# Slot table of a routed feed-forward layer: rank counts in shared step 1, one-hot tables per pick, table products between the down products

## The edit

The rank counts on TensorE move from shared step 4 to step 1, and on VectorE the pick of the groups and experts, the tile ranges and the slots stand earlier among the shared products. `tile_of` and `lane_of` become fp32, and each one-hot of one pick is made by one `tensor_scalar` compare against the number of its partition; the compare of the tile also multiplies by the token's number. Instead of 16 wide operations and 16 products there are 128 small ones. `HOT_ORDER` names the tiles of `lane_hot` in the order in which their place in memory comes free: the first eight are made once six of the eight shared gate and up products are done, the others after all eight. The 64 table products are split in two halves of 32, ahead of the down products of steps 6 and 7. `add_to_x(1)` stands behind the second one-hot tile, `add_to_x(2)` behind the eighth, and the products of steps 6 and 7 behind the fifth and ninth.

```diff
-RANK_STEP = 4
-HOT_TILES = 4
+RANK_STEP = 1
+TABLE_PARTS = {6: (0, 8), 7: (8, 16)}
+
+HOT_ORDER = (0, 1, 2, 3, 4, 5, 8, 13, 6, 7, 9, 10, 11, 12, 14, 15)
+HOT_EARLY = 8
...
-    tile_of, lane_of = (sb(n, [P, T, 8], FP16) for n in ("tile_of", "lane_of"))
+    tile_of, lane_of = (sb(n, [P, T, 8]) for n in ("tile_of", "lane_of"))
...
-            def slot_table():
-
-                for n in range(N_PICKS):
-                    if n % TOP_EXPERTS == 0:
-                        pe.wait_ge(hot_ready, n // TOP_EXPERTS + 1)
-                    last = nc.tensor.matmul(table_bank[:, 0:ROUTED_TILES], lane_hot[:, n, :], tile_hot[:, n, :],
-                                            start=(n == 0), stop=(n == N_PICKS - 1))
+            def slot_table(first, end):
+
+                for place in range(first, end):
+                    pe.wait_ge(hot_ready, place + 1)
+                    for k in range(TOP_EXPERTS):
+                        n = HOT_ORDER[place] * TOP_EXPERTS + k
+                        last = nc.tensor.matmul(table_bank[:, 0:ROUTED_TILES], lane_hot[:, n, :], tile_hot[:, n, :],
+                                                start=(place == 0 and k == 0),
+                                                stop=(place == T - 1 and k == TOP_EXPERTS - 1))
                 last.then_inc(table_done, 1)
...
                 if m == RANK_STEP:
                     slot_ranks()
+                if m in TABLE_PARTS:
+                    slot_table(*TABLE_PARTS[m])
                 shared_down(m)
-            slot_table()
...
-            def one_hots():
-
-                for t in range(0, T, HOT_TILES):
...
-                    nc.vector.tensor_tensor(tile_hot[:, rows, :].rearrange("p (t k) i -> p t k i", k=TOP_EXPERTS),
-                                            ids(tile_ids, ROUTED_TILES), spread(tile_of, ROUTED_TILES),
-                                            ALU.is_equal).then_inc(tile_hit, 1)
-                    nc.vector.tensor_tensor(lane_hot[:, rows, :].rearrange("p (t k) l -> p t k l", k=TOP_EXPERTS),
-                                            ids(lanes, P), spread(lane_of, P), ALU.is_equal)
...
-                        nc.vector.tensor_scalar_mul(tile_hot[:, rows, :], tile_hot[:, rows, :], token_ids[:, u:u + 1])\
-                          .then_inc(hot_ready, 1)
+            def one_hots(t):
+
+                for k in range(TOP_EXPERTS):
+                    n = t * TOP_EXPERTS + k
+                    nc.vector.tensor_scalar(lane_hot[:, n, :], lanes[:, :], lane_of[:, t, k:k + 1], None, ALU.is_equal)
+                    last = nc.vector.tensor_scalar(tile_hot[:, n, :], tile_ids[:, :], tile_of[:, t, k:k + 1],
+                                                   token_ids[:, t:t + 1], ALU.is_equal, ALU.mult)
+                last.then_inc(hot_ready, 1)
...
             group_scores()
-            shared_product(0)
             dve.wait_ge(order_done, 1)
             pick_group(0)
+            shared_product(0)
+            pick_group(1)
             shared_product(1)
-            pick_group(1)
             drop_groups()
+            best_experts()
             shared_product(2)
-            best_experts()
             take_out()
             shared_product(3)
             add_to_x(0)
             expert_weights()
+            tile_ranges()
             shared_product(4)
+            slots()
             shared_product(5)
-            add_to_x(1)
-            tile_ranges()
-            shared_product(6)
-            slots()
-            shared_product(7)
-            add_to_x(2)
-            dve.wait_ge(gu_done, SHARED_STEPS)
-            one_hots()
+            dve.wait_ge(gu_done, SHARED_STEPS - 2)
+            for place, t in enumerate(HOT_ORDER):
+                if place == HOT_EARLY:
+                    dve.wait_ge(gu_done, SHARED_STEPS)
+                one_hots(t)
+                if place == 1:
+                    add_to_x(1)
+                if place in (4, 8):
+                    shared_product(6 if place == 4 else 7)
+                if place == HOT_EARLY - 1:
+                    add_to_x(2)
             tile_experts()
             add_to_x(3)
```

More of the change, by code:

```diff
@@ L535, in moe_phase @@
         staged = [sem(f"staged{i}") for i in range(LATE_STAGES)]
-        ranks_done, tile_hit, hot_ready, table_done, offsets_ready, table_ready = map(sem, (
-            "ranks_done", "tile_hit", "hot_ready", "table_done", "offsets_ready", "table_ready"))
+        ranks_done, hot_ready, table_done, offsets_ready, table_ready = map(sem, (
+            "ranks_done", "hot_ready", "table_done", "offsets_ready", "table_ready"))
         gathered = [sem(f"gathered{i}") for i in range(ROW_SLOTS // 2)]
@@ L944, in slots @@
                                                         slot_best[:, :, :], ALU.mult, ALU.add))
-            def one_hots():
-                for t in range(0, T, HOT_TILES):
[L949 to L956, removed]
-                    nc.vector.tensor_tensor(tile_hot[:, rows, :].rearrange("p (t k) i -> p t k i", k=TOP_EXPERTS),
-                                            ids(tile_ids, ROUTED_TILES), spread(tile_of, ROUTED_TILES),
-                                            ALU.is_equal).then_inc(tile_hit, 1)
-                    nc.vector.tensor_tensor(lane_hot[:, rows, :].rearrange("p (t k) l -> p t k l", k=TOP_EXPERTS),
-                                            ids(lanes, P), spread(lane_of, P), ALU.is_equal)
-                    dve.wait_ge(tile_hit, t // HOT_TILES + 1)
-                    for u in range(t, t + HOT_TILES):
-                        rows = slice(u * TOP_EXPERTS, (u + 1) * TOP_EXPERTS)
-                        nc.vector.tensor_scalar_mul(tile_hot[:, rows, :], tile_hot[:, rows, :], token_ids[:, u:u + 1])\
-                          .then_inc(hot_ready, 1)
+            def one_hots(t):
[5 more added lines that the diff above has]
+                last.then_inc(hot_ready, 1)
             def tile_experts():
@@ L972, in tile_experts @@
                                                  tile_end[:, :].unsqueeze(1).broadcast_to(by_tile), ALU.is_ge))
-                dve.wait_ge(table_done, 1)
+                dve.wait_ge(table_done, len(TABLE_PARTS))
                 nc.vector.tensor_copy(slot_token[:, :], table_bank[:, 0:ROUTED_TILES]).then_inc(table_ready, 1)
```

## The computation

```python
x = x + _L0_xattn_ref(ctx_2048, ctx_2048, _layernorm(x), L0_xattn_ssm_kernel, L0_xattn_D, 8)
x = x + _L0_ffn_ref(_layernorm(x), ...)
x = x + _L1_xattn_ref(_layernorm(x), ctx_2048, ctx_2048)
x = x + _L1_ffn_ref(_layernorm(x), ...)

# _L0_ffn_ref
scores = jax.nn.sigmoid(hidden @ gate_weight.T)
scores_for_choice = scores + bias[None, :]
group_scores = jax.lax.top_k(grp, 2)[0].sum(-1)              # grp: choice as [T, 4, 4]
group_idx = jax.lax.top_k(group_scores, 2)[1]
masked = jnp.where(score_mask, scores_for_choice, -jnp.inf)   # two groups stay
topk_idx = jax.lax.top_k(masked, 4)[1]
topk_weight = 2.5 * take(scores, topk_idx) / (sum + 1e-20)
g = jnp.einsum('th,nfh->ntf', hidden, gate_w)
u = jnp.einsum('th,nfh->ntf', hidden, up_w)
routed = jnp.einsum('ntf,nhf,tn->th', silu(g) * u, down_w, weight_matrix)
out = routed + _swiglu(hidden, sh_gate_w, sh_up_w, sh_down_w)
```

## Baseline

| what | value |
|---|---|
| time, median of 3 runs | 846.88 us (844.93 to 847.0) |
| the profiled execution: its time, its span | 847.47 us, 845.7 us |
| PE (TensorE) busy | 739.0 us, 87% |
| DVE (VectorE) busy | 560.3 us, 66% |
| ACT (ScalarE) busy | 321.4 us, 38% |
| POOL (GpSimd) busy | 462.2 us, 55% |
| mean granted TensorE clock | 0.928 of full speed |
| share of the chain that ended last | PE 42%, DVE 8%, issue 4%, ACT 4%, POOL 2% |

### Profiler output for the unedited kernel

The page is one execution under the profiler, slowest core; times in us unless marked ns, Lnnn a source line. Parts: engine busy times, 40 slices in busy tenths (PEclk is TensorE's granted clock), DMA queues, the critical chain, the costliest instruction groups (busy, mean ns, idle before and its releaser), DMA issues.

```text
span 845.7 us, 14774 instructions
## 1 busy us (share of the span) xinstructions
PE 739.0 (87%) x5249; PEld 667.1 (79%) x5249; DVE 560.3 (66%) x1348; ACT 321.4 (38%) x656; POOL 462.2 (55%) x528
## 2 busy tenths in 40 slices
PE   3999969984799998037889999999999999999996
PEld 2343339763699997026889999999999999999996
DVE  5688887769666664366766667667676676565532
ACT  2100013551366665235344434443444344433321
POOL 3788846441776660544527647466366464453532
PEclk9999995896799999558999999999999999999998
DMA  8400002585477676553201101002011010000000
GB/s 269 143 20 19 0 27 75 134 183 101 114 199 207 196 163 143 180 154 96 81 1 54 36 9 56 26 20 70 1 57 33 14 39 26 2 14 1 2 13 13
DMA packets 42295, 63.16 MB, mean 75 GB/s; under 512 B 7120, under 2 KB 31728, under 8 KB 41968
## 3 DMA queue, kind: packets, MB, share of 16 engines
q1 hardware_dynamic: 33776, 38.71, 14.2%
q0 software_dynamic: 8352, 23.47, 12.5%
q10 hardware_dynamic: 96, 0.04, 0.0%
HBM read 47.37 MB, written 14.84 MB: 74 GB/s over the span
## 4 chain that ended last, share of the span: by engine, by line
PE 42%; DVE 8%; issue 4%; ACT 4%; POOL 2%; DMA 0%; POOLq 0%; ACTq 0%; DVEq 0%
PE bank L1230 15%; PE bank L1215 8%; PE bank L1258 6%; PE bank L1272 3%; PE bank L1246 3%; PE bank L1308 2%; DVE hid_lo L1716 2%; PE bank L1285 2%; ACT att_weights L1423 1%; POOL rows_back L1492 1%; DVE att_scaled L1628 1%; PE bank L1346 1%; DVE lora_w_lo L1583 1%; DVE am_lo L1705 1%; DVE att_minus_top L1614 1%
## 5 line engine op out<-in xcount | busy, mean ns | idle before, releaser
L1510 POOL TENSOR_TENSOR hid<-hid,rw_sb 128x256 f32<-128x256 f32 x112 | 90.3, 806 | 154.4 <-DVE hid L1710 154.0
L1710 DVE TENSOR_TENSOR hid<-hid,bank 128x256 f32<-128x256 f32 x112 | 46.7, 418 | 124.8 <-ACT hid L1391 124.8
L1230 PE MATMUL bank<-am_hi,lora_w_hi 128*128 128x256 f32 x448 | 126.2, 282 | 1.5 <-DVE am_lo L1705 1.5
L1230 PE MATMUL bank<-am_lo,lora_w_hi 128*128 128x256 f32 x448 | 126.0, 281 | 0.0
L1230 PE MATMUL bank<-am_hi,lora_w_lo 128*128 128x256 f32 x448 | 126.0, 281 | 0.0
L1391 ACT ACTIVATE hid<-bank 128x256 f32<-128x256 f32 x112 | 42.7, 384 | 179.9 <-PE bank L1230 179.8
L818 POOL DMA_INDIRECT rows_in<-y_scratch,slot_token x80 | 76.7, 959 | 47.1 <-issue 26.4
L1492 POOL DMA_INDIRECT rows_back<-slots_scratch,comb_idx x64 | 66.7, 1042 | 37.8 <-POOLq L526 22.2
L1230 PEld LDWEIGHTS bank<-am_hi,lora_w_hi 128*128 128x128 f32 x448 | 84.7, 189 | 1.7 <-issue 1.7
L1230 PEld LDWEIGHTS bank<-am_hi,lora_w_lo 128*128 128x128 f32 x448 | 84.9, 190 | 0.0
L1230 PEld LDWEIGHTS bank<-am_lo,lora_w_hi 128*128 128x128 f32 x448 | 84.7, 189 | 0.0
(11 more groups left out here) (257 smaller groups left out, 2222.0 us busy)
## 6 DMA issues: line engine op xcount, KB each, us to landing
slots_scratch<-y_out SPq DMA_DIRECT2D x40, 256.0 KB, 2.9
lora_stage<-in_lora_weights SPq DMA_DIRECT2D x16, 384.0 KB, 3.4
rows_in<-in_moe_weights SPq DMA_DIRECT2D x10, 384.0 KB, 4.0
moe_w_lo<-in_moe_weights POOLq DMA_DIRECT2D x10, 384.0 KB, 6.3
stage<-in_moe_weights SPq DMA_DIRECT2D x8, 384.0 KB, 5.7
x_sb<-in_x SPq DMA_DIRECT2D x4, 512.0 KB, 5.5
ctx_t<-in_ctx_t SPq DMA_DIRECT2D x2, 1024.0 KB, 8.3
y_scratch<-moe_y SPq DMA_DIRECT2D x8, 256.0 KB, 2.2
```

Source lines behind the costliest of these rows:

```text
L1230: last = nc.tensor.matmul(x_banks[F % 2][:, w * GT:(w + 1) * GT], wp, ap, start=False, stop=(half == 1 and k == 2), skip_group_check=True)
L1510: nc.gpsimd.tensor_tensor(f[:, F % 2, k, :], f[:, F % 2, k, :], rw_sb[:, F // FB % 2, k, :], ALU.mult)\
L1710: nc.vector.tensor_tensor(f[:, F % 2, k, :], f[:, F % 2, k, :], x_banks[F % 2][:, GT:2 * GT], ALU.mult)\
```

## Forecast, written ahead of the run

VectorE was taken to set the pace from the picks to the first gather. Cheaper one-hot tables 4.1 plus idle time saved 6.0 minus 0.5 given back made 9.6 us less, so 837.3 us, range 832.5 to 842.5.

## Measured

The kernel needs nearly the same time, 0.45% more.

| | before | after |
|---|---|---|
| time, median of 12 runs each | 845.96 us (844.43 to 847.0) | 850.21 us (846.86 to 853.3) |
| ratio, 95% interval | | 1.0045 (1.0029 to 1.0061) |
| profiled execution: its time, its span | 847.47, 845.7 us | 849.34, 847.6 us |
| DVE busy | 560.3 us | 567.2 us |
| first shared product to the slot table's copy | 62.54 us (148.36 to 210.90) | 64.69 us (148.84 to 213.53) |

The account below looks back on a forecast made before the run.

Parts of the forecast that it names:

- pricing a small compare by the fixed cost of another kind of instruction: One-hot tables on VectorE: 64 lane compares at 0.124 us and 64 tile compares at 0.102, 14.5 against 18.6, 4.1 us less.
- That idle time would be filled by the earlier order: VectorE's idle 3.48 us before the product of step 5 and 2.56 before the rank counts would go, 6.0 us.
- give-back: TensorE's waits for the picks and before step 4's down product, about 2 us each, cost VectorE's path about 0.5 us.
- The wait before the down product of step 4: On TensorE, add_to_x(1) coming later makes it wait about 2 us; part of the 0.5 us given back on VectorE's path.
- The strongest way to be slower: One-hot tables on VectorE: compares not overlapping, some 0.23 us each, 29.4 us for 128, about 852 us; slower in all: 0.05.

## Looking back

### Why the prediction was wrong

The forecast was 9.6 us less, 837.3 us. Measured were 4.2 us more, 850.2, ratio 1.0045 (1.0029 to 1.0061).

**Main cause, shown: the 128 small compares cost VectorE more than the wide ones.** Put alone into the old kernel, they took it from 845.55 to 851.49 us, 5.9 us more, and the tables from 18.6 to 24.6 us on VectorE. With wide compares put back into the new order the kernel took 845.51 us, as much as before the change. The table's end on VectorE is what the routed stage waits for, and in these two runs the time moved with it nearly microsecond for microsecond.

**The step that failed: pricing a small compare by the fixed cost of another kind of instruction.** The forecast took 0.065 us fixed from sixteen tiny maxima (0.083 us apart), laid the rest of a product of 320 fp16 elements (0.21 us apart) on its elements at 0.46 ns each, and got 0.124 and 0.102 us for a lane and a tile compare, 14.5 us for 128, a gain of 4.1. (A line through its own two rows gives 0.076 us and 0.43 ns, so 15.4 us and a gain of 3.2; that slip is small.) Measured were 0.163 and 0.211 us, 23.9 us, which is 6.1 more than the 17.8 us of undisturbed wide work; stalls behind GpSimd's operations came on top in both. The product of 320 reads one number per partition, as the lane compare does, and the maxima read none. Two sizes with one such number give another split: 0.2125 us for 320 and 0.163 for 128 elements are 0.26 ns per element and 0.13 us fixed, and that gives 0.15 us for 80 elements, as was measured. A run with four forms of the tile compare took the fixed part apart: 0.09 us with constants only, 0.15 with one number per partition, 0.21 with two, and no cost for a second operation. The tile compare reads two. The Trainium skill, "Vector Engine (DVE) Microarchitecture Reference", section "Measured stream behaviour on trn2", gives some 75 ns per instruction after overlap, from long streams of 32-bit numbers. With the 21 ns of 80 elements at 0.26 ns that makes an estimate of 0.096 us, near the 0.09 measured with constants only; the other forms cost more than that.

**That idle time would be filled by the earlier order: mechanism right, give-back mis-sized.** The forecast was 6.0 us of idle time saved and 0.5 given back. The two waits of 3.48 and 2.56 us did go. But the rank counts in step 1 made TensorE wait 2.79 us for the picks, its down product came late, and VectorE then stood 3.92 us before it could add that product to x. The forecast saw TensorE's wait, about 2 us, and put down half a microsecond for it on VectorE's path. That idle time still fell by 4.9 us in the traces (9.80 to 4.89), near the forecast's 5.5, is luck: VectorE's first two waits shrank by 2.8 us, which the forecast had not counted. With the counts in step 2 and nothing else changed the kernel took 846.43 us against 846.33 of before (ratio 1.0003), so this wait was worth some 3.6 us of the time (0.42 of a per cent by the two ratios, give or take 0.24). Against the old order with the small compares (851.49 us) the new order gained 1.3 us with the counts in step 1 and 5.1 with them in step 2. So the 5.5 that the forecast gave the order came near only with step 2. Either repair, the wide compares or the later counts, takes the whole loss away, for each is worth about as much as the loss.

**A cost that the forecast left out: more stalls.** Begun earlier, the tables run beside three operations of GpSimd and not one, and VectorE stands still behind each: 2.9 us in place of 0.8 in the traces.

**The wait before the down product of step 4 was next to harmless, as forecast.** It was 5.4 us, not 2. Cutting it to 1.46 left the kernel at 848.65 us, 1.1 us less by the ratios and within the noise; and with the counts in step 2 it was still 5.38 us long while the loss was gone.

**The strongest way to be slower was named and underrated.** It had the small compares not overlapping, at 0.23 us each, and 852 us. They did overlap (0.24 and 0.30 us long, 0.187 apart in the mean); that the time came out at 850.2, near its figure, is in part the stalls. The chance of slower was put at 0.05, though the price of an instruction form not yet seen carried a large part of the sum.

**The sum.** From the traces the stretch up to the table's copy grew by 2.15 us: tables 8.2 more (6.1 for the form of the compares, 2.1 for stalls), idle time 4.9 less, and about 1 less of stalls elsewhere. The two profiled executions differ by 1.9 us, the medians by 4.2. Profiled executions here lay up to 2.7 us off the medians of their kernels, and VectorE's idle time in the old order was 9.80, 9.25 and 6.87 us in three traces, less where the granted clock was higher. That spread is large enough to hold the difference; that it does was not shown. The odd one out is the kernel before. In the five other kernels that were timed several times the stretch took 65.61, 64.69, 64.12, 59.86 and 59.80 us, while their medians were 851.49, 850.21, 848.65, 845.51 and 846.43. The two traces of before have 62.54 and 61.99 us at a median of 846, some 2 us more than that series would give. Why stays open.

### What to carry to other kernels

Price a small instruction by another of the same form, operands included, at two sizes: start-to-start distances give the fixed part and the slope. Three wide operations at about 1.1 ns per element (1.22 us for 4 picks) can beat eight small ones at 0.26 ns (1.50), and where each element is cheap, the fixed part and the numbers read per partition are what the small ones pay for. Before one moves a consumer forward on an in-order engine, look at when its input is ready: work that is early in TensorE's queue but not ready holds up what stands behind it, and the engine that waits for that pays. One step later, the same move made neither TensorE nor VectorE wait for it. Work that is moved can also meet other company: look at what the neighbour engines run at the new time. The wide compares together with the counts in step 2 were not run.

### What the runs showed of the hardware

- On VectorE the instruction behind a `tensor_scalar` of 80 fp16 elements started 0.09 us after it where it had constants only, 0.15 with one per-partition number and 0.21 with two; a second arithmetic operation cost nothing.
- A compare of 0.30 us took 1.25 when it started while GpSimd ran a 1.30 us tensor operation; it ended about when that did. Three such stalls cost 2.9 us.
- After the same TensorE wait of 2.3 us the granted clock fell in both traces of the kernel before and not in that of the old order with small compares (0.68 in the first against 1.00 over the same 4 us), between its levels of 1.2 and 2.4 GHz, and VectorE's wait for the next product was 3.48 or 1.93 us accordingly.
